# When the resident weights and the first three weight chunks are split into high and low parts

### Which function is being tuned?

```python
# x (4, 512, 512), ctx (4, 512, 128), float32
x = x + attention(layernorm(x), ctx, ctx)      # 16 heads of 32, 4 key heads, rms norm, rope, causal softmax, @ w_out.T
x = x + ffn(layernorm(x))

def ffn(x):                                    # T = 2048 tokens of 512
    probs = softmax(xt @ w_router)             # 128 experts
    topk_p, topk_idx = top_k(probs, 4)
    topk_w = topk_p / (sum(topk_p) + EPS)
    gate = (xt @ w_gate).reshape(T, 8, 256)
    up = (xt @ w_up).reshape(T, 8, 256)
    basis = silu(gate) * up
    p = amplitudes[..., 0] ** 2 + amplitudes[..., 1] ** 2
    mix = p / (sum(p) + EPS)                   # 128 x 8, a fixed table
    mixed = einsum('tek,tki->tei', mix[topk_idx], basis)
    down = einsum('tei,ih->teh', mixed, w_down)
    out = einsum('teh,te->th', down, topk_w * expert_scale[topk_idx])
    return out + silu(xt @ shared_w_gate) * (xt @ shared_w_up) @ shared_w_down
```

### What does the change do?

ScalarE's `resident_high` and VectorE's `resident_low` of slot 36 are gone. In their place VectorE makes both parts, one operation at the end of each of the slots 12, 13, 14, 15, 16 and 18. The mixture table goes from slot 32 to the end of slot 19. The first chunk is split in slots 15 to 18, the second in 29 to 31, the third in 37 to 39; all later chunks as before.

```diff
--- before.py
+++ after.py
@@ -36,6 +36,8 @@
 
 PREP = dict(key_squares=(-39, 4, -29, -10), key_scale=(-36, 5, -26, -7), query_scale=(-35, 9, -23, -6))
 SPLIT = dict(high=(3, 2), low=(2, 1))
+FIRST_SPLIT = dict(high=((15, 17), (29, 30), (37, 38)), low=((16, 18), (30, 31), (38, 39)))
+RESIDENT, MIX_TABLE = (12, 13, 14, 15, 16, 18), 19
 MOMENTS = (-39, -38, 4, 7, -32, -27, -13, -9)
 CONTEXT, STORED = -46, 0
 ROPE3 = (-33, -32, -15, -9)
@@ -387,8 +389,12 @@
 
         def splits(s, name):
 
-            return [(i, k) for i, at in enumerate(chunk_slot) for ks, ahead in zip(((0, 1), (2, 3)), SPLIT[name])
-                    if s == at - ahead for k in ks]
+            found = []
+            for i, at in enumerate(chunk_slot):
+                early = FIRST_SPLIT[name]
+                places = early[i] if i < len(early) else [at - ahead for ahead in SPLIT[name]]
+                found += [(i, k) for ks, place in zip(((0, 1), (2, 3)), places) if s == place for k in ks]
+            return found
 
 
 
@@ -930,13 +936,6 @@
                 e.wait_ge(s_chunk[i % WR][k // 2], 16 * (i // WR + 1))
                 e.activation(w_h[:, i % WR, k, :], w_raw[:, i % WR, k, :], ACT.Copy).then_inc(s_wh, 1)
 
-            def resident_high():
-                e.wait_ge(s_rt, 16)
-                e.activation(rt_w[:, :, 0:NE], rt_raw[:, :, NE:2 * NE], ACT.Copy).then_inc(s_rth, 1)
-                e.wait_ge(s_wd, 16)
-                for k in range(KD):
-                    e.activation(wd_h[:, k, :], wd_raw[:, k, :], ACT.Copy).then_inc(s_wdh, 1)
-
             def turned_high(n):
                 e.wait_ge(s_turn, n + 1)
                 if n - 2 > U0:
@@ -1064,8 +1063,6 @@
                     normalize(g)
                 if (g := mixture(s, "turn_x")) is not None:
                     x_high(g)
-                if s == START[0] + 4:
-                    resident_high()
                 if (p := routing(s, "choose")) is not None:
                     router_exp(p)
                 for u, m in first_pass_tiles(s)[:1]:
@@ -1260,13 +1257,23 @@
                 e.tensor_tensor(w_l[:, i % WR, k, :], w_raw[:, i % WR, k, :], f32(w_h[:, i % WR, k, :]), ALU.subtract
                                 ).then_inc(s_wl, 1)
 
-            def resident_low():
-                e.wait_ge(s_rth, 1)
-                e.tensor_tensor(rt_w[:, :, NE:2 * NE], rt_raw[:, :, NE:2 * NE], f32(rt_w[:, :, 0:NE]), ALU.subtract).then_inc(s_rtl, 1)
-                for k in range(KD):
+            def resident_weights(step):
+
+                if step == 0:
+                    e.wait_ge(s_rt, 16)
+                    e.tensor_copy(rt_w[:, :, 0:NE], rt_raw[:, :, NE:2 * NE]).then_inc(s_rth, 1)
+                elif step == 1:
+                    e.wait_ge(s_rth, 1)
+                    e.tensor_tensor(rt_w[:, :, NE:2 * NE], rt_raw[:, :, NE:2 * NE], f32(rt_w[:, :, 0:NE]), ALU.subtract
+                                    ).then_inc(s_rtl, 1)
+                elif step < 2 + KD:
+                    k = step - 2
+                    e.wait_ge(s_wd, 16)
+                    e.tensor_copy(wd_h[:, k, :], wd_raw[:, k, :]).then_inc(s_wdh, 1)
+                else:
+                    k = step - 2 - KD
                     e.wait_ge(s_wdh, k + 1)
-                    e.tensor_tensor(wd_l[:, k, :], wd_raw[:, k, :], f32(wd_h[:, k, :]), ALU.subtract
-                                    ).then_inc(s_wdl, 1)
+                    e.tensor_tensor(wd_l[:, k, :], wd_raw[:, k, :], f32(wd_h[:, k, :]), ALU.subtract).then_inc(s_wdl, 1)
 
             def x_low(g):
                 cols = slice(g % TT * P, (g % TT + 1) * P)
@@ -1387,10 +1394,6 @@
                     low(n)
                 if s - 1 in fillers:
                     evict[fillers[s - 1][0]](fillers[s - 1])
-                if s == START[0]:
-                    mixture_table()
-                if s == START[0] + 4:
-                    resident_low()
                 for u, m in first_pass_tiles(s)[1:]:
                     row_max(u, m)
                 if (p := routing(s, "keep")) is not None:
@@ -1427,6 +1430,10 @@
                 for i, k in splits(s, "low"):
                     if k not in POOL_LOW:
                         weights_low(i, k)
+                if s in RESIDENT:
+                    resident_weights(RESIDENT.index(s))
+                if s == MIX_TABLE:
+                    mixture_table()
```

### What does the profiler show before the change?

The page is one execution under the profiler, slowest core; times in us unless marked ns, Lnnn a source line. Parts: engine busy times, 40 slices in busy tenths (PEclk is TensorE's granted clock), DMA queues, the critical chain, the costliest instruction groups (busy, mean ns, idle before and its releaser), DMA issues. The chain is left out here.

```text
span 828.9 us, 15292 instructions
## 1 busy us (share of the span) xinstructions
PE 769.7 (93%) x4180; PEld 610.2 (74%) x4180; DVE 654.1 (79%) x1635; ACT 577.7 (70%) x1413; POOL 530.1 (64%) x685
## 2 busy tenths in 40 slices
PE   2668799999999999999999999999999999999998
PEld 2545577777777778777778788777887887788876
DVE  7656787879788788788888797788778887688774
ACT  3867887778778667687788686687786775654542
POOL 4546679775687859785577958876465615662561
PEclk9967999999999999999999999999999999999999
DMA  8322144454445445644545435554445435444550
GB/s 291 115 68 73 38 133 167 146 185 133 158 158 173 150 154 191 220 143 151 177 167 176 128 130 175 172 177 142 158 158 174 149 122 189 162 164 142 206 186 26
DMA packets 57052, 127.03 MB, mean 153 GB/s; under 512 B 10920, under 2 KB 28040, under 8 KB 56968
## 3 DMA queue, kind: packets, MB, share of 16 engines
q1 hardware_dynamic: 56968, 126.04, 45.7%
HBM read 107.55 MB, written 4.46 MB: 135 GB/s over the span
## 5 line engine op out<-in xcount | busy, mean ns | idle before, releaser
L1607 PE MATMUL u<-w_h,t_h 128*128 128x512 f32 x640 | 259.1, 405 | 5.4 <-POOL w_l L889 2.5
L1607 PE MATMUL u<-w_h,t_l 128*128 128x512 f32 x640 | 250.4, 391 | 0.0
L1607 PE MATMUL u<-w_l,t_h 128*128 128x512 f32 x640 | 250.4, 391 | 0.0
L1260 DVE TENSOR_TENSOR w_l<-w_raw,w_h 128x512 fp32r<-128x512 f32 x288 | 249.1, 892 | 0.3 <-ACT w_h L931 0.3
L931 ACT ACTIVATE w_h<-w_raw 128x512 fp32r<-128x512 f32 x384 | 218.9, 620 | 9.4 <-DMA w_raw<-in_w_units 9.2
L889 POOL TENSOR_TENSOR w_l<-w_raw,w_h 128x512 fp32r<-128x512 f32 x96 | 139.4, 1452 | 89.6 <-ACT w_h L931 89.6
L965 ACT ACTIVATE scores<-scores,mx 128x384 f32<-128x384 f32 (+1 forms) x224 | 128.5, 574 | 73.0 <-DVE mx L1203 72.1
L897 POOL TENSOR_TENSOR macc<-macc,gb 128x256 f32<-128x256 f32 x112 | 106.5, 954 | 69.5 <-DVE gb L1363 69.1
L1607 PEld LDWEIGHTS u<-w_h,t_h 128*128 128x128 f32 x640 | 120.6, 188 | 33.6 <-issue 7.2
L1203 DVE CUSTOM_DVE_ANT_0 scores<-s,mask_qk 128x384 f32<-128x384 f32 (+1 forms) x224 | 112.3, 503 | 39.5 <-PE s L1483 39.0
L1607 PEld LDWEIGHTS u<-w_h,t_l 128*128 128x128 f32 x640 | 120.2, 188 | 26.9
(11 more groups left out here) (150 smaller groups left out, 1195.5 us busy)
## 6 DMA issues: line engine op xcount, KB each, us to landing
w_raw<-in_w_units SPq DMA_DIRECT2D x160, 512.0 KB, 4.2
w_raw<-in_w_out_t SPq DMA_DIRECT2D x16, 512.0 KB, 4.5
w_raw<-in_shared_w_down SPq DMA_DIRECT2D x16, 512.0 KB, 4.5
q_st<-turned_h SPq DMA_DIRECT2D x232, 32.0 KB, 2.7
out<-x SPq DMA_DIRECT2D x16, 256.0 KB, 2.1
q_st<-turned_l SPq DMA_DIRECT2D x116, 32.0 KB, 2.6
x<-in_x SPq DMA_DIRECT2D x3, 1024.0 KB, 9.3
k_st<-turned_h SPq DMA_DIRECT2D x48, 32.0 KB, 2.7
```

Of the source, the lines that this page charges most:

```text
L1260: e.tensor_tensor(w_l[:, i % WR, k, :], w_raw[:, i % WR, k, :], f32(w_h[:, i % WR, k, :]), ALU.subtract).then_inc(s_wl, 1)
L1607: last = e.matmul(u_bank[n % 2][:], t[:, k, cols], ww[:, i % WR, k, :], start=(k == 0 and m == 0), stop=(k == KC - 1 and m == 2))
```

### How fast was the old version?

| | before |
|---|---|
| time, median of 3 | 831.18 us |
| the profiled execution's own time | 830.64 us |
| its span | 828.9 us |
| TensorE matmul (PE) busy | 769.7 us, 93% |
| TensorE weight load (PEld) busy | 610.2 us, 74% |
| VectorE (DVE) busy | 654.1 us, 79% |
| ScalarE (ACT) busy | 577.7 us, 70% |
| GpSimd (POOL) busy | 530.1 us, 64% |

### What was expected?

TensorE was taken as the limit behind the first 110 us (busy in 93%). 1.94 + 0.70 = 2.6 us, plus up to 1, minus up to 1, near 2.8: 831.2 - 2.8 = 828.4 us, between 825.2 and 831.3.

### Faster or slower?

About level: a run takes 0.23% less time than it did.

The changed kernel takes 829.73 us (median of 22 runs, 827.13 to 833.03) against 831.64 us for the kernel before in the same sessions (22 runs, 829.83 to 833.31). The ratio is 0.9977 with a 95% interval of 0.9969 to 0.9986: faster by 0.23%, or 1.9 us (1.2 to 2.6). The profiled execution took 830.06 us, its span is 828.3 us; before it was 830.64 and 828.9. So the two profiled executions differ by only 0.6 us, while the medians differ by 1.9: one execution of either kernel can lie a microsecond or more off its median. From a trace I therefore take what a wait ends on and how far one stretch moved, and from the timed runs how much it brought.

The account below looks back on a forecast made before the run.

Parts of the forecast that it names:

- Slot 36, counted as 1.94 us: Slot 36: without the block the row maximum starts 2 to 3 us earlier, so TensorE's 1.94 us wait goes.
- The third chunk, counted as 0.70 us: Slots 42 and 43: a unit's first product no longer waits 0.70 us for the third chunk's split.
- The allowance of "at most 1 us" for further small waits: Around slots 36, 42 and 43: further small waits removed, counted as at most 1 us of gain.
- The early work, counted as 0 to 1 us and hidden in the load wait: Slots 12 to 19: about 6 us more VectorE work; delay to about 3.5 us vanishes in TensorE's 3.56 us query-load wait.
- The strongest rival of the prediction: Slots 12 to 18: longer scores-to-value-products chain exceeds the load wait, clock stays low; costs about 2 us, 833 us; slower 0.10.
- The clock: Much of the early stretch: the granted clock, below full there, named as an upside without a size.
- Won early, kept to the end: Behind the first 110 us TensorE is the limit, so time won early should mostly survive to the end.

### Why was the prediction right, and where its sum was not?

The forecast was 828.4 us, a gain of 2.8 us, between 825.2 and 831.3. Measured were 829.73 us and a gain of 1.9 us (1.2 to 2.6): the direction and the range held, the gain was put some 0.9 us too high. Several terms were off and partly cancelled, so that the number came this near is in part luck. In the traces of the two kernels, from 37 us on, TensorE lost 0.99 us to the early work and 0.58 us between 62 and 87 us (0.52 of it where the clock came back later), gained 2.13 us in slot 36, lost 0.27 us, gained 1.66 us at the third chunk, lost 1.13 us by 145 us and gained 0.2 us in all the rest: 1.0 us gained on balance. The forecast's own terms, 1.94 and 0.70 us with up to 1 us on either side, centre on 2.6 us; what made 2.8 us of it, it doesn't say.

**The main cause of the gain.** Splitting weights stood in the way of attention work at two spots of the first 115 us, and both are cleared. In slot 36 VectorE split the resident weights in one block while TensorE waited for a row maximum; around slot 44 the third chunk's split held up its first product and an exponential. In the trace of the changed kernel TensorE gains 2.13 us at the first and 1.66 us at the second. The gain at the third chunk was 1.3 to 1.7 us in every run that moved its split. Timed apart, moving only the resident weights gave 0.8 us (-0.2 to 1.9), moving only the chunks 2.1 us (0.7 to 3.4), the whole change 1.9 us (1.2 to 2.6). With the resident weights split in slots 32 and 33 in place of 36, and nothing added early, it was 1.2 us (0.2 to 2.1). With the chunks moved alone the 1.94 us wait of slot 36 stayed; with the resident weights moved alone the 0.76 us wait for the exponential stayed, while the 0.70 us wait ahead of the chunk's first product shrank to 0.22. So the wait of slot 36 goes with the resident weights, and most of what is gained at the third chunk goes with its own split.

**Slot 36, counted as 1.94 us: right.** TensorE's wait of 1.94 us for the row maximum went in every kernel without the block, and stayed at 1.94 us where only the chunks were moved, to the places of the change. The step was 2.12 to 2.14 us in each of four traces. What the forecast didn't name is another wait that stands close, for GpSimd's rope tile: in a run with 1.3 us of GpSimd work put ahead of that tile, TensorE's wait for it grew from 1.26 to 3.61 us.

**The third chunk, counted as 0.70 us: mis-sized.** It was worth 1.66 us. I took the one wait whose releaser was the low part. The same two low parts (1.28 us) held a row maximum of VectorE back, ScalarE waited 0.96 us for it, and TensorE waited 0.76 us for the exponential that ScalarE did next; that wait went as well. The allowance of "at most 1 us" for further small waits held about this much: 0.96 us here and 0.19 us in slot 36.

**The early work, counted as 0 to 1 us and hidden in the load wait: the amount at the upper end, the reason only half right.** I argued that a delay of up to 3.5 us in slots 12 to 18 vanishes, because TensorE waits that long for query loads which VectorE does not bound. The mechanism is real, as the traces of the parts show: with the resident weights alone the load wait was 3.24 us, with the chunks alone 1.95 us, and by 62 us neither had lost more than 0.05 us. But I didn't work out how long the delay would be with all of it together. With the mixture table it is 8.2 us of VectorE work in this trace, where I had put down 6, and 2.3 us on ScalarE. The product at the end of the chain from row maxima through exponentials and copies came 3.53 us late. Adding up the parts would not have told this either: it came 1.68 us late with the first chunk alone and 0.65 us with the resident weights and the mixture table, 2.33 us together. The load wait was gone, and behind it stood 1.05 us of a new wait for a row maximum, because VectorE was still behind. By 62 us the kernel had lost 0.99 us. With 4.4 us of VectorE work more in the same slots it lost 4.75 us there and was 2.7 us slower than the changed kernel. The strongest rival of the prediction was this very chain; it came about, at a size that leaves the gain standing.

**The clock.** I had named it as an upside. Between 92 and 98 us the clock did rise: before, the granted clock fell to half for part of it (0.83 of full over 90 to 100 us), after it stayed at 1.00. It brought no time, as TensorE waited there for other engines and the offset went from -0.07 us at 89.46 to +0.20 at 108.90. Earlier the clock was lower: 0.50 of full over 40 to 52 us after the change against 0.78 before, and in the projection products TensorE came back from the lower level (1.2 GHz) to the higher (2.4 GHz) at about 76.5 us in place of 74, where the lag grew from 1.53 to 2.05 us. In a run with nothing added ahead of slot 29 the clock was at 0.50 over 40 to 52 us as well, so I can't put this down to the change.

**Won early, kept to the end: the step that was furthest off.** I wrote that time won in the first 110 us should mostly survive, and put down nothing for what is given back. Behind 145 us it does survive: the lead of 0.33 us at 142.68 us is the lead at 168.11, and it is 0.55 us near the end. Between 112 and 145 us, 1.13 us went, at two spots where TensorE waits for VectorE's negated row maxima (1.7 us in all before, 2.8 us after). At the first of them the cause is seen: GpSimd had run 2.4 us ahead, and its subtraction on two SBUF inputs, 116.21 to 117.49, covered a VectorE operation on 128x8 elements, which took 0.66 us for 0.16. The same operation took 0.65 to 0.67 us in all four further runs that had the third chunk's split moved to the same place, and TensorE waited 0.68 to 0.71 us there; with the third chunk left in its place and the resident weights in slots 32 and 33 it took 0.17 us, and TensorE waited 0.20 us. The Trainium skill, "SBUF — State Buffer", section "Who interferes with whom", states that VectorE and GpSimd share one pair of ports, which whoever comes first holds for its whole instruction. This case's trace agrees, as VectorE's end follows GpSimd's by 0.03 us. In the run with the resident weights alone early the next VectorE operation on 128x8 elements took 1.19 us for 0.17, and again ended 0.03 us behind GpSimd's. The splits in the early stretch show it too: the resident low parts took 1.19 to 1.22 us beside busy GpSimd after the change and 0.69 us (the same operation on 128x512) where GpSimd was idle, in the run with that work in slot 32. What lengthened the wait at the second spot, from 1.45 to 2.09 us, is not settled.

**What stays open.** The steps of the changed kernel's trace add up to 0.82 us from slot 12 to 168 us (+0.49 to -0.33) and to 1.0 us to the end, the timed runs to 1.9 us with an interval that begins at 1.2. One profiled execution of each kernel is not enough to close that gap: the one of the kernel before lies 1.0 us below its median, and where the clock changes its level differs from one trace to the next and was worth 1.5 us in one of them. With the chunks alone moved it is wider, 2.1 us (0.7 to 3.4) by the timed runs and no gain in the trace, so how much of the time is the third chunk's and how much the first two's is not shown: the runs meant to part them put the second chunk where it cost 2.4 to 2.6 us. The two parts timed alone add up to 2.9 us and the whole gave 1.9; the difference is of the size of the 0.99 us that only the whole lost early, but the intervals are too wide to show it.

### What carries over to other kernels?

A wait of the busiest engine hides added work only up to its length: work out the delay of everything that is moved into the stretch in front of it together, on each engine of the chain, as the delays of the parts alone (1.68 and 0.65 us here) can add up to less than that of the whole (3.53 us). When work is taken out of a place, look at the waits behind it on all engines that did the work, and not only at the one that names it as its releaser. And a lead of one engine over the others changes which operations meet, so follow a gain at least to the next two waits before it is counted to the end.

### What did the runs show that I had not expected?

VectorE's copy of a piece of 128x512 to its high part takes 0.42 us; ScalarE's took 0.61 to 0.62 us. Moving the high parts to VectorE was the cheap half of the early work; the three resident low parts took 1.19 to 1.22 us each in the changed kernel, where GpSimd worked beside them, and 0.69 us where it was idle.

A single GpSimd operation of 1.26 us in the wrong slot cost 2.4 us: it delayed a rope tile, in itself slowed from 0.87 to 1.31 us per pair of operations, that stood next on the chain. In the kernel before, GpSimd is idle for 2.61 us right behind that tile.

In the kernel with only the resident weights early, TensorE fell to half its clock right behind waits of 0.66 and 2.09 us (matmuls of 128x512 started 0.43 us apart in place of 0.23), and 1.5 us went before it came back, at 145 us. The kernels before and after ran at the full clock there, behind waits of 1.45 and 2.09 us.
